# A fused block of linear attention and a gated feed-forward net: the first feed-forward unit computed plainly, and the second weight's Hadamard products placed ahead of the output products

## What was changed

The first unit (`first_unit`) no longer uses the seven combined products: it computes the two projections of each batch plainly, four products of four feature tiles each, 96 matmuls where the seven took 84. It needs only four weight parts and, per batch, two operand parts. The transposes of the pair's second batch move from the last stage of attention into this unit, and its hidden tiles are gated and stored batch by batch, with `outputs(0, 0)` first. Weight and operand sums now begin with unit 1. In every later unit `hadamard2` for the next unit stands ahead of the output products instead of behind them; the low part of its input goes from GpSimd to VectorE, behind the second block sum, and the low part of the last hidden tile goes from VectorE to GpSimd. The statistics and the normalisation of the token tiles stand earlier in VectorE's list. On the DMA queue the stores of the last attention batch come ahead of the loads of the next unit's weights, and ScalarE waits for those stores at weight part 5 instead of part 4. Some buffers change place, the two residual buffers of the last batch are reused, and the first value-weight tile is transposed one step earlier.

```diff
...
-        if q is not None:
-            load_f2(q)
-            if q + 1 < UNITS - 1:
-                load_f(q + 1, 0)
-                load_f(q + 1, 1)
         if u == 0:
+            load_f2(1)
             for t in range(TT):
                 store_x1(NB - 1, t)
+        if q is not None and q + 1 < UNITS - 1:
+            load_f(q + 1, 0)
+            load_f(q + 1, 1)
+            load_f2(q + 1)
...
-    def hadamard2(q):
+    def hadamard2(q, after_unit=None):
         pe.wait_ge(z_lo, q + 1)
         for i in range(GB):
+            if after_unit is not None:
+                pe.wait_ge(combined, after(COMBINED, after_unit, ("u3", i)))
             nc.tensor.matmul(a_ps[i][:, :], had2_r[:, :], f2z_hi[:, i, :], start=True, stop=False)
             nc.tensor.matmul(a_ps[i][:, :], had2_r[:, :], f2z_lo[:, i, :], start=False, stop=True).then_inc(f2_ps, 1)
...
-    hadamard2(0)
     for t in range(TT):
         project_tile("o", NB - 1, t)
+        if t == 1:
+            for i in range(2):
+                wait_tr(("f2", 0, i))
+            hadamard2(0)
+
+    def first_unit():
+        for j in range(2):
+            for i in range(GB):
+                n = 2 * j + i
+                hs = slice(i * P, (i + 1) * P)
+                for which in range(2):
+                    if n == 0:
+                        pe.wait_ge(ot_ready, NB * TT - 1 + which)
+                    elif which == 0:
+                        pe.wait_ge(gated, n)
+                    else:
+                        pe.wait_ge(multiplied, n)
+                    for kt in range(KT):
+                        half, k = kt // HT, kt % HT
+                        b_n = ((0, 1), (B12, 5))[j][half]
+                        if n == 0 and k == 0:
+                            pe.wait_ge(a_lo, a_count(0, 2 * which + half))
+                        if i == 0 and which == 0 and k == 0:
+                            pe.wait_ge(b_lo_dve, count(B_DVE, 0, b_n))
+                        a, x = 2 * which + half, b_slot(b_n)
+                        mm = three(bank[which][:, :], aw_hi[0][a][:, k, hs], aw_lo[0][a][:, k, hs],
+                                   bx_hi[x][:, k, :], bx_lo[x][:, k, :], kt == 0, kt == KT - 1)
+                    mm.then_inc(product_done, 1)
+                if j == 0:
+                    transposes([("h2", 1, kt) for kt in range(2 * i, 2 * i + 2)], xh2_1)
+            if j == 1:
+                pe.wait_ge(st_mod, 2 * KT)
+                hadamard2(1)
+            outputs(0, j)
...
+            hadamard2(q + 1, u)
         outputs(u, 1)
         if transposed:
             tile_transposes(u)
         outputs(u, 0, last)
-        if more:
-            hadamard2(q + 1)
-
-    ffn(0, 0, 0, pair_start=0)
-    ffn(1, 1, 1, transposed=True)
+
+    first_unit()
+    ffn(1, 1, 1, pair_start=0, transposed=True)
     for u in range(2, TT + 1):
...
-        if q == 1 and n == 4:
+            act.wait_ge(s_step, 4 * (q - 1) + {3: 1, 4: 2, 2: 3, 5: 4}[n])
+        if q == 1 and n == 5:
             for t in range(TT):
                 act.wait_ge(st_x1[t], 16 * NB)
         nc.scalar.activation(aw_hi[q % 2][n][:, :, :], a_source(q, n), ACT.Copy).then_inc(a_hi, 1)
...
+            if i == 0 and q is not None:
+                weight2_raw_hi(q)
+        prepare(0, 1, 3, 4)
         operands(0, 1)
         silu_0(0)
+        prepare(2)
         silu_0(1)
-        if q is not None:
-            weight2_raw_hi(q)
-        prepare(2)
         operands(3)
         silu_1(0)
-        prepare(3)
         silu_1(1)
-        prepare(4)
...
+    def first_unit():
+        for j in range(2):
+            for i in range(GB):
+                n = 2 * j + i
+                act.wait_ge(product_done, 2 * n + 1)
+                if j:
+                    act.wait_ge(hid_lo, n - 1)
+                nc.scalar.activation(s1[i][:, :], bank[0][:, :], ACT.Silu).then_inc(gated, 1)
+                if j == 0:
+                    stage_modulate(1, range(2 * i, 2 * i + 2))
+                act.wait_ge(multiplied, n + 1)
+                nc.scalar.activation(hd_hi[j][:, i, :], s1[i][:, :], ACT.Copy).then_inc(hid_hi, 1)
+                if j == 0 and i == 1:
+                    operand_hi(0, B12)
+                    operand_hi(0, 5)
+                    weight2_raw_hi(1)
+                    weight_hi(1, 0)
+                    weight_hi(1, 1)
+                if j == 1 and i == 0:
+                    operand_hi(0, 3)
+                    weight_hi(1, 3)
+                    weight_hi(1, 4)
+                    weight_hi(1, 2)
+        operand_hi(0, 2)
+        operand_hi(0, 4)
+        operand_hi(0, 6)
+        weight_hi(1, 5)
+        weight_hi(1, 6)
+
+    first_unit()
+    for u in range(1, UNITS):
         ffn(u)
...
+    def first_unit():
+
+        def hidden(j, i):
+            n = 2 * j + i
+            dve.wait_ge(gated, n + 1)
+            dve.wait_ge(product_done, 2 * n + 2)
+            nc.vector.tensor_tensor(s1[i][:, :], bank[1][:, :], s1[i][:, :], ALU.mult).then_inc(multiplied, 1)
+            dve.wait_ge(hid_hi, n + 1)
+            nc.vector.tensor_tensor(hd_lo[j][:, i, :], s1[i][:, :], hd_hi[j][:, i, :].bitcast(F32), ALU.subtract).then_inc(hid_lo, 1)
+
+        def evacuate(j):
+            for t in range(TT):
+                dve.wait_ge(out_full, 4 * j + t + 1)
+                nc.vector.tensor_copy(acc[:, j * TT + t, :], out_ps[t][:, :]).then_inc(out_evac, 1)
+
+        hidden(0, 0)
+        hidden(0, 1)
+        operand_lo(0, B12)
+        operand_lo(0, 5)
+        evacuate(0)
+        for which in range(2):
+            weight_tr(1, which)
+        operand_sum(0, 3)
+        hidden(1, 0)
+        operand_lo(0, 3)
+        operand_sum(0, 4)
+        hidden(1, 1)
+        operand_sum(0, 2)
+        operand_lo(0, 2)
+        operand_sum(0, 6)
+        evacuate(1)
...
+        def tile_normalise(i):
+            dve.wait_ge(ln_rstd, u)
+            nc.vector.tensor_scalar(xb[i][:, :], xb[i][:, :], mv[:, i, 0:1], rstd[:, i:i + 1],
+                                    ALU.subtract, ALU.mult).then_inc(xn_ready, 1)
+
         c11(0)
+        if tiles:
+            tile_stats(0)
         c11(1)
+        if q is not None:
+            weight2_raw_lo(q)
+        if tiles:
+            tile_stats(1)
         if u == NG - 1:
             operand_lo(1, 0)
             operand_sum(1, 3)
             operand_lo(1, 1)
         u2_sum(0)
+        if tiles:
+            tile_mean()
         u2_sum(1)
-        if 1 <= u <= TT:
-            if u == 1:
-                dve.wait_ge(xhat_ready, TT * (NB + 2))
-            else:
-                dve.wait_ge(xn_ready, 2 * u - 2)
-            for i in range(2):
-                dve.wait_ge(ld_xb[i], 16 * u)
-                nc.vector.bn_stats(stats[:, i, :], xb[i][:, :]).then_inc(ln_step, 1)
         if u == NG - 1:
             operand_sum(1, 4)
         u4_sum(0)
         u4_sum(1)
-        if u == 0:
-            for t in range(TT):
-                add_residual(dve, NB - 1, t)
-            for which in range(2):
-                weight_tr(q, which)
-        if 1 <= u <= TT:
-            for i in range(2):
-                dve.wait_ge(ln_step, 5 * u - 4 + i)
-                nc.vector.bn_aggr(mv[:, i, :], stats[:, i, :]).then_inc(ln_step, 1)
-            dve.wait_ge(ln_step, 5 * u - 1)
-            nc.vector.tensor_scalar(ve[:, 0:2], mv[:, 0:2, 1], EPS_LN, None, ALU.add).then_inc(ln_step, 1)
+        if tiles:
+            tile_normalise(0)
         c12(0)
+        if tiles:
+            tile_normalise(1)
         c12(1)
         if u == NG - 1:
             operand_lo(1, 3)
...
         u3_sum(0)
         c22(1)
         hidden_lo(1, 0)
+        u3_sum(1)
         hidden(1, 1)
-        u3_sum(1)
         c21(0)
         hidden_lo(1, 1)
         c21(1)
         hidden(0, 0)
         hidden(0, 1)
         hidden_lo(0, 0)
-        hidden_lo(0, 1)
         if u == NG - 1:
             operand_sum(1, 6)
             operand_lo(1, 2)
-        if 1 <= u <= TT:
-            dve.wait_ge(ln_rstd, u)
-            for i in range(2):
-                nc.vector.tensor_scalar(xb[i][:, :], xb[i][:, :], mv[:, i, 0:1], rstd[:, i:i + 1],
-                                        ALU.subtract, ALU.mult).then_inc(xn_ready, 1)
...
+    def weight_parts(q):
+        for k in range(1, 4):
+            weight_sum(q, k)
+        weight_part_lo(q, 0)
+        weight_part_lo(q, 1)
+        weight_part_lo(q, 3)
+        weight_part_lo(q, 4)
+        weight_sum(q, 4)
+        weight_part_lo(q, 2)
+
+    weight2_raw_lo(1)
+    weight_parts(1)
+    operand_lo(0, 4)
     operand_lo(0, 6)
-    weight_part_lo(0, 6)
+    weight_part_lo(1, 5)
+    weight_part_lo(1, 6)
     def ffn(u):
         q = prep_in(u)
...
+
+        def hidden_lo():
+            pool.wait_ge(hid_hi, after(HIDDEN, u, (0, 1)))
+            nc.gpsimd.tensor_tensor(hd_lo[0][:, 1, :], u2[1][:, :], hd_hi[0][:, 1, :].bitcast(F32), ALU.subtract).then_inc(hid_lo_pool, 1)
+
         if q is not None:
```

(53 more changed lines are left out.)

235 lines of the change are left out of this document (123 added, 112 removed).

## The program it belongs to

```python
h = _layernorm(x) * (1 + ca) + sa
q, k, v = heads(h @ q_w.T + q_b), heads(h @ k_w.T + k_b), heads(h @ v_w.T + v_b)
qp, kp = elu(q) + 1, elu(k) + 1
kv = einsum('bhsd,bhse->bhde', kp, v)
z = einsum('bhsd,bhd->bhs', qp, kp.sum(axis=2))[..., None]
attn = einsum('bhsd,bhde->bhse', qp, kv) / (z + EPS)
x = x + ga * (attn @ o_w.T + o_b)
h = _layernorm(x) * (1 + cb) + sb
hidden = silu(h @ W1.T) * (h @ W3.T)
x = x + gb * (fwht(hidden) @ W2.T)
```

## The kernel as it stood

| | |
|---|---|
| median of 3 runs | 886.38 us |
| profiled execution | 884.37 us, span 882.6 us |
| TensorE (PE) busy | 786.3 us, 89% |
| VectorE (DVE) busy | 649.8 us, 74% |
| GpSimd (POOL) busy | 487.0 us, 55% |
| ScalarE (ACT) busy | 367.5 us, 42% |
| granted TensorE clock, mean | 0.969 of full speed |
| chain that ended last | PE 61%, DVE 22%, issue 6%, ACT 4%, POOL 3% |

### One profiled run, no edit

How to read it: one execution, slowest core, us unless ns; L and a number is a source line. 1 busy time by engine, 2 the same in 40 slices (tenths; PEclk the granted TensorE clock), 3 DMA queues, 4 the chain that set the end, 5 groups by cost and what they waited for, 6 DMA issues and landing times.

```text
span 882.6 us, 10381 instructions
## 1 busy us (share of the span) xinstructions
PE 786.3 (89%) x3445; PEld 615.6 (70%) x3445; DVE 649.8 (74%) x920; ACT 367.5 (42%) x617; POOL 487.0 (55%) x358
## 2 busy tenths in 40 slices
PE   6898999999996946988989899978999999999997
PEld 3674776877864735766867678766787787787775
DVE  5787484666778645889788776799868768768758
ACT  3656554664646232343434433332433333433421
POOL 4436428547459971626446165685753653653693
PEclk9999999999998987999999999998999999999999
DMA  8854324315623322322323123202431221221032
GB/s 232 183 122 144 106 62 157 104 41 187 145 71 95 84 43 78 72 58 38 78 43 72 30 43 62 82 25 96 96 60 39 46 59 38 46 58 37 0 96 95
DMA packets 199191, 71.16 MB, mean 81 GB/s; under 512 B 174428, under 2 KB 176480, under 8 KB 199144
## 3 DMA queue, kind: packets, MB, share of 16 engines
q1 hardware_dynamic: 182632, 66.39, 29.9%
q10 hardware_dynamic: 16512, 4.19, 2.1%
HBM read 57.94 MB, written 12.60 MB: 80 GB/s over the span
## 4 chain that ended last, share of the span: by engine, by line
PE 61%; DVE 22%; issue 6%; ACT 4%; POOL 3%; SPq 2%; DMA 1%; ACTq 0%; DVEq 0%
PE bank L636 19%; PE bank L638 18%; PE bank L637 18%; DVE u L1708 5%; DVE u L1667 5%; DVE hd_lo L1712 2%; SPq L498 2%; DVE xb L1801 1%; PE bank L745 1%; ACT hd_hi L1243 1%; DVE stage L1498 1%; DVE val L1377 1%; DVE bx_lo L1472 1%; DVE inv L1391 1%; PE bank L766 1%
## 5 line engine op out<-in xcount | busy, mean ns | idle before, releaser
L636 PE MATMUL bank<-bx_hi,aw_hi 128*128 128x512 f32 x448 | 176.9, 395 | 7.7 <-DVE g L1667 5.0
L638 PE MATMUL bank<-bx_hi,aw_lo 128*128 128x512 f32 x448 | 176.2, 393 | 0.0
L637 PE MATMUL bank<-bx_lo,aw_hi 128*128 128x512 f32 x448 | 176.2, 393 | 0.0
L1869 POOL TENSOR_TENSOR aw_lo<-ftr,aw_hi 128x512 fp32r<-128x512 f32 x75 | 98.6, 1331 | 82.1 <-ACT aw_hi L1044 82.0
L636 PE MATMUL bank<-f_hi,hd_hi 128*128 128x512 f32 x256 | 106.4, 416 | 41.5 <-DVE hd_lo L1712 33.4
L636 PEld LDWEIGHTS bank<-bx_hi,aw_hi 128*128 128x128 f32 x448 | 84.9, 189 | 27.5 <-issue 8.5
L1667 DVE TENSOR_TENSOR u<-bank,u 128x512 f32<-128x512 f32 x128 | 84.7, 682 | 25.2 <-PE bank L638 25.2
L637 PE MATMUL bank<-f_lo,hd_hi 128*128 128x512 f32 x256 | 102.2, 399 | 0.0
L638 PE MATMUL bank<-f_hi,hd_lo 128*128 128x512 f32 x256 | 102.0, 399 | 0.0
L637 PEld LDWEIGHTS bank<-bx_lo,aw_hi 128*128 128x128 f32 x448 | 85.0, 190 | 18.5
L638 PEld LDWEIGHTS bank<-bx_hi,aw_lo 128*128 128x128 f32 x448 | 84.8, 189 | 18.7
(11 more groups left out here) (215 smaller groups left out, 1735.7 us busy)
## 6 DMA issues: line engine op xcount, KB each, us to landing
fraw<-in_L_ffn_W_dram SPq DMA_DIRECT2D x448, 32.0 KB, 1.8
f2raw<-w_hadamard_scratch SPq DMA_DIRECT2D x15, 512.0 KB, 3.6
wmx<-in_L_wmod_dram SPq DMA_DIRECT2D x4, 1024.0 KB, 6.6
c_raw<-in_L_ffn_W_dram SPq DMA_DIRECT2D x16, 256.0 KB
xt<-_attn_hidden_states_dram SPq DMA_DIRECT2D x16, 256.0 KB, 2.7
w_hadamard_scratch<-c_out ACTq DMA_DIRECT2D x8, 512.0 KB, 4.4
x_scratch<-xt SPq DMA_DIRECT2D x16, 256.0 KB, 2.0
xp<-x_scratch SPq DMA_DIRECT2D x16, 256.0 KB, 2.7
```

Of the source, the lines that this page charges most:

```text
L636: nc.tensor.matmul(o, l_hi, r_hi, start=first, stop=False)
L637: nc.tensor.matmul(o, l_hi, r_lo, start=False, stop=False)
L638: return nc.tensor.matmul(o, l_lo, r_hi, start=False, stop=last)
L1869: nc.gpsimd.tensor_tensor(aw_lo[q % 2][n][:, :, :], a_source(q, n), aw_hi[q % 2][n][:, :, :].bitcast(F32), ALU.subtract).then_inc(a_lo, 1)
```

## Measured

The kernel now needs 5.6% less time.

The changed kernel takes 836.46 us (median of 4 runs, 830.22 to 837.20) against 886.03 us for the kernel before (4 runs, 883.72 to 886.46): a ratio of 0.9436 with a 95% interval of 0.9392 to 0.948, 49.6 us less. The forecast was 856 us, with a range of 844 to 869.

What follows compares the result with a forecast made beforehand. The prediction took TensorE to bound the kernel, its idle time being what could be won: 886.4 - 16 (first unit) - 8 (Hadamard products) - 6 (token tiles) = 856.4 us. It predicted 856 us, range 844 to 869.

Steps and rivals of the forecast that it cites:

- 16 us forecast: First unit: it was to fall from 55.4 us to 39 us, 16 us less.
- TensorE's 14.54 us gap: First unit, before its first output product: the long wait should go, with the stores issued ahead of 32 weight loads.
- the plain unit would take 39 us: First unit: 96 + 48 + 4 matmuls, 33.2 us, plus 2 us for transposes and a few microseconds of new waits.
- the sum: Whole kernel: 886.4 - 16 (first unit) - 8 (Hadamard products) - 6 (token tiles) = 856.4 us.
- The reason given: First unit: stores issued ahead of the weight loads and waited for later should end ScalarE's 13.08 us wait.
- The new waits: First unit: a few microseconds within the 39 us, as VectorE waits for the last of GpSimd's unit 1 weight parts.
- the step that failed: Later units: Hadamard products in the hidden-tile wait give 8 us, token tiles' transposes 6 us.
- 0.6 us for each of 14 units: Later units: Hadamard products (0.9 us) move into the hidden tile's low-part wait but need the last block sum; 8 us.
- 6 us for the token tiles: Token tiles' transposes: waits of 9.4 us in 8 places mostly go, with normalisation during the products; 6 us.
- the danger: Later units: more work for VectorE between the block sums could make it and GpSimd fall behind the products.
- The way to the other side: Later units: TensorE waits at a bank, 2.5 us in each of 15, about 894 us; chance of slower 0.05.

## Looking back

### Why the prediction was right in direction and wrong in size

**The main cause.** The kernel is faster because TensorE no longer waits for VectorE at the end of each feed-forward unit. In the kernel before, it waited there 18.9 us in 19 later places for the low part of a hidden tile and 9.4 us in 8 for the normalised token tiles; in the changed kernel's later units 2.3 us are left of the first and nothing of the second. The larger part of the gain lies in the later units and not in the rebuilt first one: of the 54.1 us between the two profiles, 33.2 lie from unit 2 on. The kernel before with the new orders of the later units and its old first unit took 842.64 us against 886.42, 43.8 of the 49.6 us. Alone, three of these orders gave 17.6 us (token tiles normalised earlier), 15.3 us (Hadamard products ahead of the output products) and 9.4 us (stores ahead of the loads, which acts in the first unit). With the 7.4 us that the Hadamard input's move off GpSimd added to the second of them, these make 49.7 us by plain addition, where one kernel with all of them gave 43.8: the orders overlap, above all in the units with token tiles. In those four units the tiles' order gave 15.4 us, the Hadamard products with their input 12.4 us, and all together 20.4 us, since both take away the same waits.

**The first unit: right in kind, 16 us forecast.** The forecast was that TensorE's 14.54 us gap, behind a ScalarE instruction that waited 13.08 us for the stores, would go, and that the plain unit would take 39 us. The gap went and the unit took 36.8 us instead of 55.4. With it went most of the low clock: in the kernel before the granted clock was 0.50 of full speed from 326.2 to 343.3 us, and the matmuls behind the gap started 0.43 us apart up to 343.15 us where 0.23 us is normal, which the sum did not count.

Two stages around it were not in the sum. The last part of attention ended 7.5 us earlier in the profiled execution (4.9 us in the two variants of the changed kernel that were profiled, one with the stores put back and one with a hidden tile's low part put back). In the kernel before, TensorE waited there for the input of the first Hadamard products, which stood ahead of the output projection:

```profile
281.69 0.77 PE L765 MATMUL bank<-f2z_hi,had_r 128*128 128x512 f32 x1 [5.61 <-DVE f2z_lo L1502]
```

They now stand behind its second tile and this wait is gone; no run took it away alone. And unit 1 grew by 5.2 us. To the start of unit 2 the gain is 20.9 us (18.3 us in the two variants). The reason given, the order on the DMA queue, was only one of two ways to the same end: moved alone in the old kernel the stores gave 9.4 us, but moved back behind the loads in the changed kernel they cost nothing (835.74 us).

**The new waits: expected from GpSimd's weight parts in the first unit, found in VectorE's list in unit 1.** The forecast had "a few microseconds" of them in its 39 us, because VectorE would wait for GpSimd's last weight part. VectorE's list at the end of the changed kernel's first unit shows another reason:

```profile
327.12 2.37 DVE L1555 TENSOR_TENSOR bx_lo<-stage,bx_hi 128x1024 fp32r<-128x1024 f32 x1 [1.13 <-ACT bx_hi L1090]
329.41 3.36 DVE L1580 TENSOR_TENSOR stage<-stage 128x1024 f32<-128x1024 f32 x1
332.69 2.47 DVE L1757 COPY acc<-bank 128x512 f32<-128x512 f32 x4
335.41 1.29 DVE L1589 TENSOR_TENSOR f_lo<-bank,f_hi 128x512 fp32r<-128x512 f32 x2 [0.25 <-ACT f_hi L1181]
338.87 2.37 DVE L1549 STREAM_TRANSPOSE ftr<-fraw 128x1024 f32<-128x1024 f32 x2 [2.17 <-POOL aw_lo L1993]
```

The transformed weight's low part, which frees two banks, stands behind a split, the last operand sum and four copies. TensorE waits 6.69 us for it, and nine matmuls behind the wait start 0.43 us apart instead of 0.23, in a stretch (333.6 to 340.4 us) whose granted clock is 0.50 of full speed. The wait for GpSimd's weight part that the forecast had in mind is there as well, 2.17 us, but behind that low part, where it does not hold TensorE's gap. Unit 1 takes 42.3 us, 10.1 us more than with the old first unit (32.2 us). That is where most of the plain unit's gain went: compared with the kernel that kept the old first unit, 6.3 us are left at the start of unit 2 in the changed kernel's profile, and 3.7 us in those of the two variants. The changed kernel is also faster from unit 2 on (459.5 us against 466.7), where ScalarE and GpSimd make the weight parts in another order; how much of the 6.2 us between the two medians belongs to that order was not tried. The cause of the 6.69 us wait, too, is read from the trace and was not taken away in a run.

**The later units: the step that failed.** The forecast counted 0.6 us for each of 14 units and 6 us for the token tiles, 14 us in all; from unit 2 on they gave 33.2 us. Units 5, 6 and 8 to 15 gave 17.0 us, where the forecast had 6 for these ten, and units 2 to 4 gave 15.6 us, where it had about 6. Three errors make this up.

First, a part of the change was left out of the sum, and even named as the danger: the low part of the Hadamard input, moved from GpSimd to VectorE, was seen as more work for VectorE. In the kernel before, this is what VectorE, GpSimd and TensorE did at the end of a unit:

```profile
695.42 2.71 DVE L1708 TENSOR_TENSOR u<-u,g 128x512 f32<-128x512 f32 x1
698.06 1.27 DVE L1667 TENSOR_TENSOR u<-bank,u 128x512 f32<-128x512 f32 x2
...
699.86 0.68 DVE L1708 TENSOR_TENSOR u<-u,g 128x512 f32<-128x512 f32 x1
...
695.19 2.40 POOL L1874 TENSOR_TENSOR f2z_lo<-f2raw,f2z_hi 128x1024 fp32r<-128x1024 f32 x1
697.55 1.74 POOL L1869 TENSOR_TENSOR aw_lo<-sum,aw_hi 128x512 fp32r<-128x512 f32 x1
...
698.40 0.40 PE L638 MATMUL bank<-bx_hi,aw_lo 128*128 128x512 f32 x1
700.07 0.49 PE L636 MATMUL bank<-f_hi,hd_hi 128*128 128x512 f32 x1 [1.27 <-DVE hd_lo L1712]
...
706.19 0.50 PE L636 MATMUL bank<-f_hi,hd_hi 128*128 128x512 f32 x1 [0.39 <-DVE acc L1729]
```

and in the changed kernel:

```profile
650.15 1.43 DVE L1820 TENSOR_TENSOR u<-u,g 128x512 f32<-128x512 f32 x1
...
649.72 1.32 POOL L1993 TENSOR_TENSOR aw_lo<-ftr,aw_hi 128x512 fp32r<-128x512 f32 x1
...
654.03 0.50 PE L784 MATMUL bank<-f2z_hi,had_r 128*128 128x512 f32 x1 [0.17 <-DVE u L1781]
```

The first gating product, on the path to TensorE's next work, took 2.71 us beside GpSimd's 2.40 us and takes 1.43 us now. With the Hadamard products moved alone, a unit of the second pair fell only from 33.28 to 32.65 us, the forecast's 0.6; with the Hadamard input moved as well it fell to 31.68 us, and in the changed kernel it is 31.33 us. Giving the last hidden tile's low part back to VectorE changed none of it (31.33 us, 833.54 us), so relieving VectorE of that instruction was not the reason, and the Hadamard input's move even gave VectorE more to do. What GpSimd reads beside the gating product was the reason. The Trainium skill, SBUF — State Buffer, section "Who interferes with whom", states that a VectorE instruction with two SBUF inputs contends with a GpSimd instruction that reads SBUF. The trace agrees: the gating product, both of whose inputs lie in SBUF, takes 0.68 us alone and 2.71 us beside GpSimd, while block sums with one input in PSUM keep their 0.68 us (the two at 698.06 us lie beside GpSimd's 1.74 us instruction). Over the kernel before, this product took 2.68 or 2.71 us in all eight units in which it started behind the 2.40 us instruction, and 0.68 us in the eleven places in which no GpSimd instruction lay beside it. The last 0.35 us per unit, between 31.68 and 31.33, were not tried alone; ScalarE and GpSimd make the weight parts in another order there, and without that order the kernel with the old first unit stayed at 31.68 us too.

Second, the cost of a wait was taken from the idle column. Around the 1.27 us wait above, two matmuls start 700.07 - 698.40 = 1.67 us apart where 0.23 is normal, so the wait costs 1.44 us. The column counts from the modelled end of the matmul before, 0.40 us after its start. With 136 matmuls at 0.227 us a unit needs 30.9 us; it took 33.28, so 2.4 us were lost where the two listed waits, 1.27 and 0.39 us, say 1.7. The second of them, for VectorE's copy of an output tile, was not in the forecast's sum at all, and is gone in the changed kernel.

Third, the token tiles: 6 us forecast over four units, 17.6 us with that order alone, 15.4 of them in these units. Late in VectorE's list the two normalisations took 2.91 us together, early 0.92 us each, and with them went a wait of 0.5 us for the second hidden tile's low part. A unit with tiles fell from 37.1 to 33.4 us with this order, and to 32.2 us in the changed kernel.

**The way to the other side** did not come. It was that VectorE, with more work between the block sums, and GpSimd would fall behind and hold TensorE in every later unit. In the second pair the only wait left for a block sum is 0.17 us in every other unit; unit 1 has one of 0.94 us, and unit 7 one of 2.67 us, where the kernel before had 2.42.

### What to carry to other kernels

Before moving work from GpSimd to a busy VectorE, or the other way, look at which instructions of the two meet in time: what counts is the instruction on the critical path that is stretched (here 2.71 us for 0.68), not the sum of busy time. Price a unit by its length less its matmuls at full rate, not by the listed waits, for the list reads low and leaves out short ones. And where an instruction waits for a DMA it needs only later, moving the wait and moving the DMA are two cures for one delay; test them apart before one is credited.

### What was not expected of the hardware

The same 128x512 float32 product took 0.68, 1.43, 1.71 or 2.71 us depending on what GpSimd did beside it, and ended 0.5 to 0.6 us after GpSimd's instruction in the longest case (698.13 against 697.59 us, and 687.54 against 686.99 us). The stretched instruction was the one that started second: at 628.75 us in the kernel before, the product started 0.11 us ahead of GpSimd's Hadamard input and took 0.70 us, and GpSimd's instruction took 2.86 us instead of 2.40.

The granted clock fell to 0.50 of full speed (the 1.2 GHz level of the two, 1.2 and 2.4) at 333.6 us, while TensorE stood in its 6.69 us wait, and came back at 340.4 us. In between matmuls started 0.43 us apart, nearly twice the usual 0.23 us.
